# Two cross-attention layers: the first output projection transposed, and the order of the head changed

## The edit

The first output projection changes its operands' places, so that columns of D stand on the partitions and rows of x along the free axis; the residual is loaded from the transposed input. The transposes of its result (`x2_transpose`) are gone. The sum of squares is now made by squaring into `xres` on ScalarE, three additions on GpSimd, and four products with a column of ones on TensorE; its inverse root is spread over the partitions by four transposes (`y_spread`), and unused products stand beside both. The order of the pieces in `step` is another one on every engine.

In the head the low halves of `wq`, `wv` and `wo` move from VectorE to GpSimd (ScalarE scales the weight, then copies its high half), the value products stand chunk by chunk between the maxima of tile 0 in place of the unused product in each of them, and the loads of `w2`, the residual and layer 1's images come later.

```diff
-            def project_out(a, s, k):
-                bank = free_a(a, f"y{s}") if k == 0 else ring_a[bank_a(f"y{s}")]
-                if s == 0:
+            def project_out(a, m, k):
+                bank = free_a(a, f"y{m}") if k == 0 else ring_a[bank_a(f"y{m}")]
+                if m == 0:
                     pe.wait_ge(pool_a, POOL_A.upto(a, f"ol{k}"))
-                ins = split_chunk(bank[:, :], lambda p, c: AO[:, p, c, s * P:(s + 1) * P],
-                             lambda q, c: WO[:, q, c, :], k, C)
+                ins = split_chunk(bank[:, :], lambda p, c: WO[:, p, c, m * P:(m + 1) * P], lambda q, c: AO[:, q, c, :], k, C)
...
-            def x2_transpose(b_, s):
-                bank = free_b(b_, f"x2t{s}")
+            def square_sums(b_):
+                bank = free_b(b_, "ss")
+                keep_busy(bank, 12 if static_last(b_) else 6 if static_second_last(b_) else 1)
+                pe.wait_ge(pool_a, POOL_A.upto(b_, "sa3"))
+                for s in range(SUB):
+                    ins = pe.matmul(bank[:, s:s + 1], xres[:, 0, s * P:(s + 1) * P], one[:, 0:1], start=True, stop=True)
+                ins.then_inc(pe_b, 1)
+
+            def hold_clock(b_):
+                keep_busy(free_b(b_, "rb"), 0 if static_last(b_) else 8 if static_second_last(b_) else 3)
+
+            def y_spread(b_):
+                bank = free_b(b_, "rb")
                 if static_last(b_):
-                    keep_busy(bank, 4)
-                pe.wait_ge(dve_b, DVE_B.upto(b_, f"x2_{s}"))
-                for c in range(C):
-                    ins = pe.transpose(bank[:, c * P:(c + 1) * P], ybuf[:, s, c * P:(c + 1) * P], ident[:, :])
+                    keep_busy(bank, 6)
+                pe.wait_ge(pool_b, POOL_B.upto(b_, "ry"))
+                for s in range(SUB):
+                    ins = pe.transpose(bank[:, s * P:(s + 1) * P], ry[:, s:s + 1].to_broadcast([P, P]), ident[:, :])
                 ins.then_inc(pe_b, 1)
...
+            def add_squares(a, n):
+                into, other = ((0, 1), (2, 3), (0, 2))[n]
+                pool.wait_ge(act_a, ACT_A.upto(a, f"sqy{max(other, 1)}"))
+                if n == 2:
+                    pool.wait_ge(pool_a, POOL_A.upto(a, "sa2"))
+                pool.tensor_tensor(xres[:, into, :], xres[:, into, :], xres[:, other, :], ALU.add).then_inc(pool_a, 1)
...
-            def x2_evac(b_, s):
...
-                act.activation(XT[:, :, s * P:(s + 1) * P], src, ACT.Copy).then_inc(act_b, 1)
-                act.activation(XS[:, 0, :, s * P:(s + 1) * P], src, ACT.Copy).then_inc(act_b, 1)
+            def y_sq(a, m):
+                act.wait_ge(dve_a, DVE_A.upto(a, f"y{m}"))
+                act.activation(xres[:, m, :], ybuf[:, m, :], ACT.Square).then_inc(act_a, 1)
+
+            def x2_hi(b_, m):
...
+                act.activation(XS[:, 0, m, :], XT[:, m, :], ACT.Copy).then_inc(act_b, 1)
...
+            def x2_norm(b_, m):
+                if m == 0:
+                    dve.wait_ge(pe_b, PE_B.upto(b_, "rb"))
+                dve.scalar_tensor_tensor(XT[:, m, :], ybuf[:, m, :], gout_c[:, m:m + 1], ring_b[bank_b("rb")][:, :], ALU.mult,
                                          ALU.mult).then_inc(dve_b, 1)
...
+            def weight_lo(n):
+                dst = BIG[n][2]
+                for c in range(C):
+                    pool.wait_ge(pre_act, PRE_ACT.upto(0, f"{n}{c}"))
+                    pool.tensor_tensor(dst(1, c), stage[n][:, c, :], dst(0, c), ALU.subtract).then_inc(pre_pool, 1)
...
             def max_unit(f, n):
                 m, s, half = n // 8, n % 8 // 2, n % 2
                 bank = free_f(f, f"m{n}")
-                if static_first(f):
-                    keep_busy(bank, 1)
...
-                    keep_busy(bank, (16, 26)[a])
+                    keep_busy(bank, (34, 26)[a])
...
-            for _ in range(20):
+            for _ in range(6):
                 pe.matmul(ring_f[bank_f("q0")][:, :], WKV[:, 0, 0, 0, 0:P], WKV[:, 0, 0, 1, :], start=True, stop=True)
-            dve_done("wq3")
-            query(0, 0, 0)
...
-            query(0, 1, 3)
-            values_of(0)
-            values_of(1)
-            max_unit(0, 0)
...
-            query(0, 3, 3)
-            values_of(3)
-            values_of_rest()
-            values_of_layer1()
-            max_unit(0, 16)
...
+            pe.wait_ge(pre_pool, PRE_POOL.upto(0, "wq3"))
+            for m in range(2):
+                for k in range(C):
+                    query(0, m, k)
+            for k in range(C):
+                values_of(0, k)
+            for n in range(8):
+                max_unit(0, n)
+                if n % 2:
+                    values_of(1, n // 2)
+            for k in range(C):
+                query(0, 2, k)
+            for n in range(8):
+                max_unit(0, 8 + n)
+                if n % 2:
+                    values_of(2, n // 2)
+            for k in range(C):
+                query(0, 3, k)
+            for n in range(8):
+                max_unit(0, 16 + n)
+                if n < 4:
+                    values_of(3, n)
+                else:
+                    values_of_rest(n - 4)
+            for n in range(8):
+                max_unit(0, 24 + n)
+                if n < B:
+                    values_of_layer1(n)
+                elif n == B:
+                    values_of_layer1_rest()
             max_transpose(0)
```

More of the change, by code:

```diff
@@ L199, in static_last, with static_second_last @@
     return isinstance(t, int) and t == NT - 1
+def static_second_last(t):
+    return isinstance(t, int) and t == NT - 2
 def batch_of(t):
@@ L528, in step @@
                 if b_ is not None:
-                    for n in range(3):
+                    stack1(b_, 0)
+                if f is not None:
+                    load_x(f)
+                if a is not None:
+                    next_residual(a)
+                if b_ is not None:
+                    for n in range(1, 3):
                         stack1(b_, n)
-                    stack_max1(b_)
-                    next_image1(b_)
                 if f is not None:
-                    keep_x(f)
-                    load_x(f)
                     load_xt(f)
@@ L543, in step @@
                     next_blocks0(f)
+                if b_ is not None:
+                    next_image1(b_)
+                    store(b_, 0)
+                if f is not None:
                     stack_max0(f)
                 if b_ is not None:
-                    for n in range(4):
+                    store(b_, 1)
+                if a is not None:
+                    next_values0(a)
+                if b_ is not None:
+                    for n in range(2, 4):
                         store(b_, n)
@@ L665, in step @@
                 if b_ is not None:
-                    for n in range(2, 4):
-                        norm_y(b_, n)
+                    norm_y(b_)
                 if f is not None:
@@ L673, in step @@
                         o_lo(a, n)
+                    add_squares(a, 0)
                 if b_ is not None:
-                    for n in range(4):
+                    for n in range(3):
                         add_b2(b_, n)
-            step(0, None, None)
+                if a is not None:
+                    add_squares(a, 1)
+                if b_ is not None:
+                    add_b2(b_, 3)
+                if a is not None:
+                    add_squares(a, 2)
+            norm_x(0)
+            weight_lo("wq")
+            for n in range(4):
+                x_lo(0, n)
+            for n in ("wv", "wo"):
+                weight_lo(n)
             pool.wait_ge(late_in, 48)
@@ L825, in step @@
                         exps(a, 0, n)
+                    exps(a, 1, 0)
                 if b_ is not None:
+                    x2_hi(b_, 0)
+                if a is not None:
+                    exps(a, 1, 1)
+                if b_ is not None:
+                    x2_hi(b_, 1)
+                if f is not None:
                     for n in range(2):
-                        x2_evac(b_, n)
+                        x_hi(f, n)
                 if a is not None:
-                    for n in range(3):
+                    for n in range(2, 4):
                         exps(a, 1, n)
@@ L879, in step @@
                 if a is not None:
[L880 to L888, removed]
+                    for n in range(2, 4):
+                        o_hi(a, n)
                 if f is not None:
@@ L891, in step @@
                 if b_ is not None:
+                    o1_hi(b_)
+                    for n in range(4):
+                        x_split(b_, n)
                     for n in range(4):
@@ L894, in step @@
                 if a is not None:
-                    y_sq(a, 1)
+                    for n in range(2):
+                        y_sq(a, n)
                 if f is not None:
@@ L1168, in step @@
             def step(f, a, b_):
-                if b_ is not None:
-                    for n in range(2):
```

(119 more changed lines are left out.)

565 lines of the change are left out of this document (226 added, 339 removed).

## What the kernel has to compute

```python
def layer0(x, ctx):                      # 16 heads of 32
    qn, cn = rmsnorm(x, g_q), rmsnorm(ctx, g_c)
    Q, K, V = heads(qn @ Wq), heads(cn @ Wk), heads(cn @ Wv)
    o = merge(softmax(Q @ K.T * 32 ** -0.5, masked) @ V)
    return rmsnorm(x + o @ Wo, g_out)    # g_out per column

def layer1(x, ctx):                      # 8 heads of 16
    a = merge(softmax((x @ W_q) @ (ctx @ W_k).T / 4) @ (ctx @ W_v))
    X = x + a @ W_o
    return relu(X @ w1.T + b1) @ w2.T + b2 + X
```

## Where the time went without the edit

| | |
|---|---|
| median of 3 runs | 1494.7 us (1492.25 to 1495.23) |
| the profiled execution, its time / its span | 1495.35 us / 1493.6 us |
| TensorE (PE) busy over the span | 1416.5 us (95%) |
| VectorE / ScalarE / GpSimd busy | 69% / 44% / 20% |
| TensorE busy in 380 to 1320 us, granted clock | 923.15 of 940 us, 1.00 |
| TensorE busy in 110 to 190 us, granted clock | 71.9 of 80 us, 0.83 to 0.88 |
| TensorE busy in 1400 to 1494 us, granted clock | 80.4 of 94 us, 1.00 |
| GpSimd, one 128x512 subtraction (AO) | 1370 ns |

### One profiled run, no edit

One profiled execution on the slowest core, in us unless ns is written; L12 is line 12 of the kernel. 1 busy time (PEld: TensorE's weight loads), 2 busy tenths in 40 slices (PEclk: granted clock), 3 DMA queues, 4 the chain that ended last, 5 costly groups with the idle time before them and its releaser, 6 DMA issues.

```text
span 1493.6 us, 26005 instructions
## 1 busy us (share of the span) xinstructions
PE 1416.5 (95%) x8048; PEld 569.7 (38%) x8048; DVE 1024.1 (69%) x1961; ACT 656.0 (44%) x1301; POOL 302.7 (20%) x303
## 2 busy tenths in 40 slices
PE   5789899999999999999999999999999999998988
PEld 4332334343343434343343434343443434342333
DVE  6735477786868676786868676776868676775644
ACT  4433443536354543536354543526354544525322
POOL 5002121222221121222222121212222121210201
PEclk9998899999999999999999999999999999999999
DMA  9760405041150505041240505041240505031000
GB/s 304 162 182 1 127 12 149 19 116 55 58 127 17 155 11 154 12 125 45 74 112 16 155 11 155 11 128 42 88 101 14 154 11 155 11 70 40 8 32 29
DMA packets 95106, 121.22 MB, mean 81 GB/s; under 512 B 18528, under 2 KB 55904, under 8 KB 95072
## 3 DMA queue, kind: packets, MB, share of 16 engines
q1 hardware_dynamic: 93200, 119.07, 28.4%
q10 hardware_dynamic: 1872, 1.72, 0.4%
HBM read 66.67 MB, written 22.22 MB: 60 GB/s over the span
## 4 chain that ended last, share of the span: by engine, by line
PE 74%; DVE 12%; issue 6%; ACT 5%; DMA 1%; SPq 1%; ACTq 0%; DVEq 0%; POOL 0%
PE pair L1447 42%; PE pair L1545 5%; PE pair L1601 4%; PE pair L1585 3%; PE pair L1589 3%; PE pair L1571 3%; PE pair L1641 2%; DVE XH L1152 2%; PE pair L1676 2%; PE pair L1680 2%; DVE mx L1050 2%; ACT Pr L759 1%; PE pair L1660 1%; PE pair L1460 1%; PE pair L1620 1%
## 5 line engine op out<-in xcount | busy, mean ns | idle before, releaser
L1447 PE MATMUL pair<-XH,W 128*128 128x512 f16 x1536 | 360.1, 379 | 2.2 <-DVE XH L1152 1.6
L1050 DVE TENSOR_REDUCE mx<-pair 128x2 f32<-128x308 f32 x512 | 227.2, 470 | 109.9 <-PE pair L1545 109.2
L1447 PEld LDWEIGHTS pair<-XH,W 128*128 128x128 f16 x1536 | 148.6, 98 | 161.5 <-DVE XH L1158 3.7
L1447 PE MATMUL pair<-AT,WQ 128*128 128x512 f16 x768 | 192.8, 379 | 1.0 <-DVE WQ L985 0.7
L1447 PE MATMUL pair<-WO,AO 128*128 128x512 f16 x768 | 187.2, 381 | 3.5 <-POOL AO L648 3.4
L751 ACT ACTIVATE Pr<-pair 128x512 f32<-128x512 f32 x256 | 143.6, 604 | 69.8 <-PE pair L1571 68.0
L648 POOL TENSOR_TENSOR AO<-ybuf,AO 128x512 f16<-128x512 f32 x64 | 87.0, 1370 | 336.1 <-ACT AO L765 336.1
L1115 DVE TENSOR_REDUCE mx<-pair 128x2 f32<-128x308 f32 x256 | 116.0, 476 | 51.7 <-PE pair L1641 50.8
L1545 PE MATMUL pair<-img,Qs 128*128 128x308 f16 x512 | 126.8, 298 | 8.0 <-DVE mx L1050 5.8
L652 POOL TENSOR_TENSOR ry<-msy,mhalf 128x1 f32<-128x1 f32 x64 | 42.4, 672 | 417.3 <-DVE msy L1091 417.3
L798 ACT ACTIVATE Pr<-pair 128x512 f32<-128x512 f32 x160 | 88.6, 595 | 74.6 <-PE pair L1665 66.5
(11 more groups left out here) (173 smaller groups left out, 1973.3 us busy)
## 6 DMA issues: line engine op xcount, KB each, us to landing
Qst<-Qs SPq DMA_DIRECT2D x192, 128.0 KB, 10.0
xin<-x SPq DMA_DIRECT2D x16, 1024.0 KB, 8.0
xt_in<-xt SPq DMA_DIRECT2D x16, 1024.0 KB, 10.5
xres<-x SPq DMA_DIRECT2D x16, 1024.0 KB, 5.3
out<-outb SPq DMA_DIRECT2D x64, 256.0 KB, 2.0
Q1st<-Q1s SPq DMA_DIRECT2D x192, 32.0 KB, 1.8
img<-stacks_d SPq DMA_DIRECT2D x12, 154.0 KB, 9.9
values_d<-Pr ACTq DMA_DIRECT2D x1, 1344.0 KB, 5.4
```

What stands on the lines that cost most here:

```text
L1050: dve.tensor_reduce(mx[:, s, 4 * m + 2 * half:4 * m + 2 * half + 2], ring_f[bank_f(f"m{n}")][:, 0:UNIT].rearrange("p (h k) -> p h k", h=2) ...
L1447: ins = pe.matmul(dst, lhs(p, c), rhs(q, c), start=c == 0 and n == 0, stop=c == chunks - 1 and n == len(PASSES) - 1)
```

## Forecast, written ahead of the run

The prediction took TensorE to bound the kernel, busy 923 of 940 us at full clock between 380 and 1320 us. Its sum was 1494.7 - 8 (loop) - 18 (head) + 2 (last step) = 1471 us, range 1455 to 1488.

## Timing with the edit

Faster: a run takes 1.4% less time than it did.

| | before | after |
|---|---|---|
| median, measured side by side | 1493.53 us (1492.25 to 1495.23, 4 runs) | 1473.07 us (1470.89 to 1475.32, 4 runs) |
| ratio, 95% interval | | 0.9861 (0.9841 to 0.9880) |
| profiled execution, time / span | 1495.35 / 1493.6 us | 1470.89 / 1469.2 us |
| TensorE / VectorE / ScalarE / GpSimd busy | 95 / 69 / 44 / 20% | 96 / 69 / 43 / 24% |

A forecast was written before the change was run, and what follows sets the result against it.

The forecast's parts named there:

- most of the gain lies outside the loop: Whole kernel: 8 us forecast from the loop's steps, 18 us from the head, against 2 us more at the end.
- The head: 18 us forecast: Before the first scores: low halves go to GpSimd, value products between the maxima, earlier key store; 18 us back.
- the value products' 11 us block: Head: value products standing alone, 11.29 us in one block; most expected back by running them under VectorE's reductions.
- the 6 us before it: Head: 6 us of blocks ahead of the 11 us of value products, of which most was expected back.
- the earlier keys: Head: VectorE's key chain loses two 1.33 us pieces; the earlier key store is counted within the 18 us.
- these transfers then set the first scores: End of the head: after the gain, the transfers of the stacked queries were to set the first scores; no separate size.
- The loop: 8 us forecast: All 16 steps: 0.5 us less a step, 8 us in all, from less TensorE work and four fewer ScalarE evictions.
- 0.3 to 0.7 us less work for TensorE in each step: Each step: 2.5 us of transposes removed, against added spreads 0.66, unused products at most 1.2, one-column products 0.4 us.
- four one-column fp32 products: Each step on TensorE: four added products, put at 0.4 us in all.
- The unused products: Each step on TensorE: four added, at 0.30 us each, 1.2 us at most, counted as cost.
- The way to slower: Every step: sums of squares late on GpSimd, TensorE waits 3 us, half the head's gain; near 1523 us; slower 0.10.
- The end: 2 us slower forecast: Last step: no other work hides the serial chain of squares, three GpSimd sums, spread and norm; 2 us more.

## Review

### Why the prediction was right, and where its terms were not

The forecast was 1471 us, the time is 1473.07 us. The total was right, and so was the statement that most of the gain lies outside the loop. That the total came out so near is partly luck: the head and the loop gave 11.7 us less than forecast between the profiled executions, and a step that the forecast did not price gave 13.5 us.

**The main cause.** Of the 24.4 us between the two profiled executions, 10.6 lie in the head and 13.5 in the first step behind it, where there is no layer 1 yet to fill TensorE's waits. In that step, and for about half of the head's gain, products that stood in blocks now lie between maxima that wait for VectorE's reductions. With the first output projection put back into one block ahead of the last sixteen maxima, in the first step alone, the step took 71.9 us instead of 58.3, and the kernel 1483.7 us instead of 1473.1. The block leaves gaps (3.3 us for GpSimd's low half, then maxima at the pace of VectorE), and the granted clock falls in them, to 0.58 and 0.60 in stretches of 10 us, so that what comes next is slower too. The kernel before shows the same: a wait of 3.06 us for GpSimd, then a clock of 0.58 while the maxima stand alone and of 0.50 in the filler behind them.

**The head: 18 us forecast, 10.6 measured at the first scores.** This is the term that was mis-sized. The forecast took most of the value products' 11 us block and of the 6 us before it as gain, and added the earlier keys. With the value products in blocks again and all else as after the change, the first scores came at 98.5 us instead of 93.0: their place is worth 5.5 us there. The rows show three reasons. Of the 96 products of the 11 us block twelve are not value products but the last query chunk, 2.76 us, which stands alone after the change too. A maximum with an unused product took 0.55 us, the pace of VectorE; with three value products (0.65 us) it took 0.78 us and TensorE had no idle time between them, so that such a wait hides some 0.4 us of them and not all. And TensorE now waits 1.28 and 0.64 us for the split queries, where the blocks stood before. The other 5.1 us come from the earlier start of the maxima, at 55.7 us instead of 62.1: the kernel before had waited 5.96 us for VectorE's low halves of the value weights, and now the keys' way through device memory ends last. Of these 6.4 us some 1.6 go again behind the maxima, where the filler and the transfers of the stacked queries take 7.4 us with the blocks, and took 5.8 us before. That these transfers then set the first scores was forecast, and held: with 16 unused products instead of 34 TensorE waited 4.0 us for them, and the first scores came at 93.2 us all the same. What the low halves on GpSimd, the earlier keys and the later loads are worth one by one was not tried.

**The first step: nothing forecast, 13.5 us measured.** The forecast ended the head's account at the first scores. The page before had a sign of this: the stretch from 110 to 190 us stood at a granted clock of 0.83 to 0.88, in a kernel whose loop runs at 1.00. Three parts of it were tried one by one. The longer filler ahead of the first scores: with 16 products instead of 34 in the kernel after, the clock fell to 0.60 for 16.8 us, and the step took 63.7 us, 5.4 us more. The same 34 products in the kernel before made the step 2.9 us shorter and its start 1.7 us later, and the whole did not change beyond the scatter (ratio 0.9995, 0.9982 to 1.0007), since waits that come later took a part back. So the parts do not add. The order: with the same filler in both kernels the step is 8.1 us shorter after the change (63.7 against 71.8 us with 16 products) or 10.6 us (58.3 against 68.9 us with 34), and this is what the order, the loads and the rest of the change share; the 13.6 us of the block above are more than the old order itself costs. The loads of rows ahead of the stacked queries were a rival: with the residual's load moved behind them in the kernel before, the first step became 3.4 us shorter, and with the loads early and the block put back the whole gain was gone. By these numbers the order is the larger share; the exact split stays open.

**The loop: 8 us forecast, 3.7 measured, 1.4 of it in the second step.** The forecast had 0.3 to 0.7 us less work for TensorE in each step (its own prices leave 0.2 us with the unused products in full). It priced four one-column fp32 products, for which its rows had no line, at 0.4 us a step; in one step of the loop the trace has 1.05 us. With 0.60 us of spreads and 1.21 us of unused products that is 2.86 us, against the 2.48 us of transposes removed: TensorE's busy time rose from 82.1 to 82.6 us. The step still went from 83.65 to 83.49 us, because TensorE's idle time in it fell from 1.5 to 0.9 us; which part of the new order did that was not tried. As far as the rows tell, the cost of a one-column product is its weight load: the eight loads of a step fill 0.97 of the 1.05 us, and the trace has 191 ns for one of them, and 98 ns for an fp16 load of the same 128x128. The Trainium skill, "TensorE: Matmul & The Clock Gate", section "Weight-path perf modes — Fast Weight Load (FWL) and DoubleRow", says that the fast weight load is on when the number of weights is 128 and the type is not fp32; the two numbers agree with it.

**The unused products.** The forecast counted them as cost. They are close to free and not idle: without the four in each step, a step in which the clock held took 83.40 us, 0.09 us less, but in two steps of three the granted clock fell to 0.83 over the first 10 us, these steps took 84.3 to 84.9 us, and the kernel 1481.0 us.

**The way to slower.** The forecast feared that the sums of squares come late on GpSimd and hold TensorE by 3 us in every step (48 us in 16 steps; its sum has 45). TensorE waited for them 2.5 us in all 16 steps together, ahead of the weight loads of the one-column products.

**The end: 2 us slower forecast, 3.3 measured.** No run took this apart. But executions of five kernels with the new end took 147.7 to 149.1 us for it, and two with the old end (the kernel before, and the same with 34 unused products) 145.8 and 147.0 us: the end is slower by something between 0.7 and 3.3 us.

### What to carry to other kernels

Cut the two traces at the same product of every step before explaining a difference: here a table of five parts showed that over half of the gain lay in one step out of sixteen. Work of a pipelined loop that fills a wait in the full step leaves that wait bare in the first step, where a stage is still missing, so look at that step's order by itself. When an unused product keeps the clock, price it by taking it away, not by its duration.

### What the runs showed of the hardware

- A gap can cost more than itself: after 4.0 us of waiting ahead of the first scores, the granted clock was 0.60 over the next 16.8 us, and the step behind the gap grew by 5.4 us. In short windows of that stretch the clock stands at 0.50 (97 to 105 us) or at 1.00 (from 109 us), its two levels of 1.2 and 2.4 GHz; 0.60 is the mean over both.
- Without the unused products the same step of a loop fell into two classes, 83.4 us with the clock at 1.00 and 84.3 to 84.9 us with 0.83 in the first 10 us, by turns of three: one quick, two slow. In the slow step of 488.00 us TensorE had no idle time longer than 0.5 us in the 5 us in which the clock fell.
- A 1 MB load issued just ahead of 256 KB stores made their landing 4.0 us instead of 2.0 in the median of a step, and a step of the loop 5 us longer, because VectorE waited for their buffer with its next work behind the wait. The Trainium skill, "DMA: Bandwidth & Descriptors", section "Queues, rings and completion order", says that each DMA engine takes the descriptors of a ring in order; the later landing fits that.
